# Second attention of a four-layer block: q and k projected into strips of 32 rows, scores in plain fp32 for four heads at once

**Profiler page.** One profiled execution on the slowest core, in us unless ns is written; L12 is line 12 of the kernel. 1 busy time (PEld: TensorE's weight loads), 2 busy tenths in 40 slices (PEclk: granted clock), 3 DMA queues, 4 the chain that ended last, 5 costly groups with the idle time before them and its releaser, 6 DMA issues. The chain is left out here.

```text
span 1136.3 us, 20924 instructions
## 1 busy us (share of the span) xinstructions
PE 998.8 (88%) x6998; PEld 777.0 (68%) x6998; DVE 602.3 (53%) x1782; ACT 537.3 (47%) x1019; POOL 344.0 (30%) x365
## 2 busy tenths in 40 slices
PE   2998989898989897689899999994589899889985
PEld 1766767675757574455799999994467677667764
DVE  5324253536363525539455555651357767777663
ACT  3544343434333431101366565551367777677772
POOL 1000003031303030414244444445776435631000
PEclk9999999999999998689999999996589999999997
DMA  8994000000000010143476777642221111100000
GB/s 237 103 285 169 1 20 27 30 25 33 28 11 29 11 38 1 43 161 129 130 205 213 211 216 214 211 134 79 60 62 39 34 42 37 55 18 18 0 10 19
DMA packets 79901, 96.24 MB, mean 85 GB/s; under 512 B 9024, under 2 KB 69872, under 8 KB 79840
## 3 DMA queue, kind: packets, MB, share of 16 engines
q1 hardware_dynamic: 62432, 68.60, 21.5%
q0 software_dynamic: 6144, 16.34, 4.5%
q10 hardware_dynamic: 11264, 10.49, 2.7%
HBM read 60.21 MB, written 35.64 MB: 84 GB/s over the span
## 5 line engine op out<-in xcount | busy, mean ns | idle before, releaser
L1893 ACT ACTIVATE area<-area,c_max_neg 128x256 f32<-128x256 f32 x256 | 116.5, 508 | 44.1 <-DVE c_max_neg L1820 42.7
L821 ACT ACTIVATE a_probs<-a_scores 128x1024 f32<-128x1024 f32 x64 | 65.5, 1025 | 139.4 <-PE a_sums L960 138.9
L1820 DVE CUSTOM_DVE_ANT_0 area<-c_scores,rel_bias 128x256 f32<-128x256 f32 x256 | 97.6, 419 | 63.0 <-PE c_scores L2020 43.5
L683 DVE TENSOR_SCALAR a_probs<-a_probs 128x1024 f32<-128x1024 f32 x64 | 44.4, 694 | 153.6 <-ACT a_probs L821 153.6
L2029 PE MATMUL c_turn<-ident,area 128*128 128x128 f32 x512 | 86.2, 293 | 5.8 <-ACT area L1893 5.1
L1427 PE MATMUL m_h<-m_xeT_hi,m_w_hi 128*128 128x320 f32 x256 | 80.0, 313 | 3.7 <-DVE m_xeT_lo L1287 3.7
L1160 POOL TENSOR_TENSOR m_w_lo<-m_w,m_w_hi 128x512 fp32r<-128x512 f32 x32 | 41.6, 1301 | 128.9 <-ACT m_w_hi L1314 127.5
L1428 PE MATMUL m_h<-m_xeT_lo,m_w_hi 128*128 128x320 f32 x256 | 79.6, 311 | 0.0
L1429 PE MATMUL m_h<-m_xeT_hi,m_w_lo 128*128 128x320 f32 x256 | 79.6, 311 | 0.0
L2029 PEld LDWEIGHTS c_turn<-ident,area 128*128 128x128 f32 x512 | 55.4, 144 | 34.4 <-issue 15.3
L366 POOL DMA_INDIRECT scratch_xe<-area,r_send_index x64 | 65.8, 1028 | 41.9 <-DVE r_send_index L334 24.5
(11 more groups left out here) (289 smaller groups left out, 2740.5 us busy)
## 6 DMA issues: line engine op xcount, KB each, us to landing
m_w<-in_L_ffn_w SPq DMA_DIRECT2D x96, 256.0 KB, 3.8
scratch_xe<-a_zeros SPq DMA_DIRECT2D x40, 256.0 KB, 3.5
m_xe<-scratch_xe SPq DMA_DIRECT2D x32, 256.0 KB, 2.6
scratch_oe<-m_oe ACTq DMA_DIRECT2D x32, 256.0 KB, 4.4
scratch_rel<-a_prep SPq DMA_DIRECT2D x1, 4088.0 KB, 43.1
rel_bias<-scratch_rel SPq DMA_DIRECT2D x1, 3072.0 KB, 12.6
x_all<-in_x SPq DMA_DIRECT2D x8, 256.0 KB, 3.3
a_cin<-in_ctx SPq DMA_DIRECT2D x8, 256.0 KB, 3.8
```

The source lines that it names most:

```text
L821: nc.scalar.activation(probs[:, g % 2], ps_scores[:, g % 2], ACT.Exp, scale=SC).then_inc(exp_ready, 1)
L1820: nc.vector.tensor_tensor_reduce(s_neg[:, h % 2, t, :], ps_scores[:, h % 2, t, :], rel_bias[:, h, (1 - t) * P:(1 - t) * P + S], 1.0, 3.0e3 ...
L1893: nc.scalar.activation(probs[:, h % 2, t, :], s_neg[:, h % 2, t, :], ACT.Exp, bias=max_neg[:, h % 2, t:t + 1], scale=-1.0).then_inc(probs_ ...
```

**Starting point.**

| quantity | value |
|---|---|
| median of three runs | 1144.36 us |
| profiled execution: its own time / its span | 1137.98 us / 1136.3 us |
| TensorE / VectorE / ScalarE / GpSimd busy, whole span | 88% / 53% / 47% / 30% |
| granted TensorE clock, mean | 0.947 |

**Computes.**

```python
# H = 16 heads, D = 256, DK = 16, S = 256 rows of query and of key, B = 8
def _L1_xattn_ref(query, key, value, Wq, bq, Wk, bk, Wv, bv, Wo, bo, rel):
    q, k, v = proj(query, Wq, bq), proj(key, Wk, bk), proj(value, Wv, bv)
    scores = einsum('bhqd,bhkd->bhqk', q, k) * SCALE + rel_bias(rel, s)[None]
    p = softmax(scores, axis=-1)
    x = einsum('bhqk,bhkd->bhqd', p, v)
    return x.transpose(0, 2, 1, 3).reshape(b, s, H * DK) @ Wo + bo

x = x + tanh(g_xattn[1]) * _L1_xattn_ref(_layernorm(x), ctx, ctx, ...)
x = x + tanh(g_ffn[1]) * _L1_ffn_ref(_layernorm(x), L1_ffn_weight)
```

**Modification.** Four heads share one tile of q and one of k: head j of a group lies on rows 32j to 32j + 15, its other 16 rows being zero weights. The projection writes those strips straight from weights padded to 512 columns; the stacks and their selectors are gone. Scores are plain fp32 matmuls on 16 rows. The unit of work becomes four heads by one query tile, eight units a batch. The PSUM banks are divided anew: four for scores (one per head of the unit, a single buffer), one for turned probabilities (it was two), one for the product with v, two work banks (they were three). The work that other batches need is placed in two halves of each unit.

```diff
-        l1_parts = {n: [sb(f"l1_{n}_{part}", [P, C, D], F32R) ...
+        l1_parts = {n: [sb(f"l1_{n}_{part}", [P, C, H1 * 32 if n in ("wq", "wk") else D], F32R) ...
...
+                for n in ("wq", "wk"):          # in layer1_weights, during the experts
+                    for part in range(2):
+                        nc.vector.memset(l1_parts[n][part][:].bitcast(F32), 0.0).then_inc(own_dve, 1)
...
-    WORK = 3
+    GROUPS = H // GR
+    U = GROUPS * T
+    WORK = 2
-        ps_scores = ps("scores", [P, 2, T, S])
-        ps_turn = ps("turn", [P, 2, T, S])
-        ps_o = ps("o", [P, 2, S])
+        ps_scores = ps("scores", [P, GR, 512])
+        ps_turn = ps("turn", [P, 2, T, P])
+        ps_o = ps("o", [P, 512])
-        qk2 = {n: [sb(f"{n}_{part}", [P, C, S], F32R) for part in ("hi", "lo")] for n in ("q", "k")}
-        stacked = {n: [sb(f"{n}S{i}", [P, M, S], F32R) for i in range(2)] for n in ("q", "k")}
+        strips = {n: [sb(f"{n}S{i}", [P, GROUPS, S]) for i in range(2)] for n in ("q", "k")}
-        USES = (("ctx", True, 0), ("oj0", False, 2), ("oj1", False, 2), ("k", True, 2), ("o", False, 4), ("x", True, 4), ("y", False, 6),
-                ("k0", True, 6), ("q", True, 7), ("k1", True, 8), ("q0", True, 9), ("q1", True, 10), ("v", True, 11),
-                ("x3", False, 11), ("k2", True, 12), ("ff", False, 13), ("k3", True, 14), ("q2", True, 15), ("q3", True, 15))
+        USES = (("ctx", True, 0, 0), ("kA", True, 1, 0), ("oj0", False, 1, 1), ("kB", True, 2, 0), ("oj1", False, 2, 1), ("x", True, 2, 1),
+                ("o", False, 3, 0), ("qA", True, 3, 1), ("y", False, 4, 0), ("qB", True, 5, 0), ("x3", False, 6, 0), ("v", True, 7, 0),
+                ("ff", False, 7, 1))
...
+            def bias(b, u):                      # VectorE
+                g, t = divmod(u, T)
+                dve.wait_ge(probs_ready, GR * units(b, u - 2))
+                dve.wait_ge(scores_ready, units(b, u))
+                for j in range(GR):
+                    nc.vector.tensor_tensor_reduce(s_neg[:, u % 2, j, :], ps_scores[:, j, 0:S], rel_bias[...], 1.0, 3.0e38,
+                                                   ALU.add, ALU.min, max_neg[:, u % 2, j:j + 1]).then_inc(biased, 1)
+            def slot(b, p, more, behind):        # VectorE
+                for u in range(U):
+                    copy_probs(b, 2 * u)
...
+                    if after(b, u, more):
+                        bias(*after(b, u, more))
+                    empty_banks(take, b, p, u, 0, more, behind)
+                    if more and u == 0:
+                        front(b + 1, 1 - p, 0)
+                    copy_probs(b, 2 * u + 1)
+                    empty_banks(take, b, p, u, 1, more, behind)
...
             def slot(b, p, more, behind):        # ScalarE
+                for u in range(U):
+                    copy_probs(b, 2 * u)
+                    if after(b, u, more):
+                        exps(*after(b, u, more), (0, 1))
+                    if u % T == 0 and u:
+                        parts_out(b, u // T - 1)
+                    elif u == 0 and behind:
+                        parts_out(b - 1, GROUPS - 1)
+                    empty_banks(take, b, p, u, 0, more, behind)
+                    if after(b, u, more):
+                        exps(*after(b, u, more), (2, 3))
+                    copy_probs(b, 2 * u + 1)
+                    empty_banks(take, b, p, u, 1, more, behind)
...
-            def scores(b, p, h):
-                m, at = h // 2, slice(64 * (h % 2), 64 * (h % 2) + 64)
-                pe.wait_ge(biased, T * heads(b, h - 2))
-                for t in range(T):
-                    ins = nc.tensor.matmul(ps_scores[:, h % 2, t, :], stacked["q"][p][at, m, t * P:(t + 1) * P], stacked["k"][p][at, m, :],
-                                           start=True, stop=True)
+            def scores(b, p, u):
+                g, t = divmod(u, T)
+                pe.wait_ge(biased, GR * units(b, u - 1))
+                for j in range(GR):
+                    at = slice(j * STRIP, j * STRIP + DK)
+                    ins = nc.tensor.matmul(ps_scores[:, j, 0:S], strips["q"][p][at, g, t * P:(t + 1) * P], strips["k"][p][at, g, :],
+                                           start=True, stop=True)
                 ins.then_inc(scores_ready, 1)
+            def turn_probs(b, u, k):
+                pe.wait_ge(probs_ready, GR * units(b, u - 1) + 2 * k + 2)
+                wait_copied(pe, b, 2 * u + k - 1)
+                for i in range(2):
+                    for tk in range(T):
+                        ins = nc.tensor.transpose(ps_turn[:, i, tk, :], probs[:, u % 2, 2 * k + i, tk * P:(tk + 1) * P], ident[:])
+                ins.then_inc(turned, 1)
...
             def slot(b, p, more, behind):        # TensorE
+                for u in range(U):
+                    turn_probs(b, u, 0)
+                    if u + 1 < U:
+                        scores(b, p, u + 1)
...
+                    if u % T == 0 and u:
+                        values(b, p, u // T - 1)
...
+                    for name, ahead in uses_at(u, 0, more, behind):
+                        use(name, b + 1 if ahead else b - 1, 1 - p)
+                    turn_probs(b, u, 1)
+                    for name, ahead in uses_at(u, 1, more, behind):
+                        use(name, b + 1 if ahead else b - 1, 1 - p)
```

More of the change, by code:

```diff
@@ L1123, in _ @@
                 sp.dma_start(d, r.partition_broadcast(P)).then_inc(l1_loaded, 16)
+            sp.wait_ge(b_zeroed, 1)
             for n, r in enumerate((bq1, bk1)):
-                sp.dma_start(b_cols[:, n, :], r.rearrange("(c p) -> p c", p=P), allow_slow_non_contiguous=True).then_inc(l1_loaded, 16)
+                strips = r.rearrange("(g j i) -> j i g", j=4, i=DK)
+                for j in range(4):
+                    sp.dma_start(b_cols[32 * j:32 * j + DK, n, :], strips[j], allow_slow_non_contiguous=True).then_inc(l1_loaded, 16)
             sp.dma_start(rel_bias[:], bass.AP(scratch_rel.tensor, P - 1, [[4 * P - 2, P], [P * (4 * P - 1), H1], [1, 3 * P]])).then_inc(bias_loaded, 16)
@@ L1189, in _, with strip_columns @@
             router.on_vector(dve)
[L1191 to L1201, removed]
+            def strip_columns(w):
+                return w.rearrange("p c (h i) -> p c h i", h=H1)[:, :, :, 0:DK]
             def layer1_weights():
-                dve.wait_ge(l1_loaded, 16 * 9)
+                dve.wait_ge(l1_loaded, 16 * 15)
                 nc.vector.tensor_scalar(l1_rows["wq"][:], l1_rows["wq"][:], -SCALE1, None, ALU.mult).then_inc(own_dve, 1)
@@ L1547, in xattn1 @@
          v_ready, own_front_rstd, own_late_rstd, x3_ready, x3n_ready, fin_ready) = [sem(n) for n in names]
[L1548 to L1551, removed]
+        ready = {u[0]: sem(f"{u[0]}_in_bank") for u in USES}
+        hi_out = {n: sem(f"{n}_hi_out") for n in ("ctx", "o", "x3", "x")}
         bank_free = [sem(f"bank_free{i}") for i in range(WORK)]
@@ L1566, in slots @@
             slot(B - 1, 1, False, True)
[L1568 to L1582, removed]
@@ L1585, in xattn1, with uses_at, empty_banks @@
[L1585 to L1590, removed]
+        def uses_at(u, half, more, behind):
+            return [(n, ahead) for n, ahead, at, part in USES if (at, part) == (u, half) and (more if ahead else behind)]
+        FIRST = [n for n, ahead, _, _ in USES if ahead and n[0] not in "xq"] + [n for n, ahead, _, _ in USES if ahead and n[0] in "xq"]
+        def empty_banks(take, b, p, u, half, more, behind):
+            for name, ahead in uses_at(u, half, more, behind):
+                take(name, b + 1 if ahead else b - 1, 1 - p)
@@ L1591, in heads, with after, units, groups @@
+        def after(b, u, more):
+            return (b, u + 1) if u + 1 < U else (b + 1, 0) if more else None
+        def units(b, u):
+            n = U * b + u + 1
             return max(n, 0) if isinstance(n, int) else n
-        def groups(b, h):
-            n = H // GR * b + h // GR + 1
+        def groups(b, g):
+            n = GROUPS * b + g + 1
             return max(n, 0) if isinstance(n, int) else n
[L1598 to L1603, removed]
+        def copies(b, n):
+            if n < 0:
+                b, n = b - 1, T * U + n
+            by_dve = sum(1 for m in BY_DVE if m <= n)
+            n_act, n_dve = (T * U - len(BY_DVE)) * b + n + 1 - by_dve, len(BY_DVE) * b + by_dve
@@ L1770, in take @@
                                                 ALU.subtract).then_inc(free, 1)
[L1771 to L1778, removed]
                     elif name == "v":
                         dve.wait_ge(ready["v"], b + 1)
-                        dve.wait_ge(pv_ready, groups(b - 2, H - 1))
+                        dve.wait_ge(pv_ready, groups(b - 2, GROUPS - 1))
                         nc.vector.tensor_tensor(v_cols[p][:, :, :, 0:DK], bank.rearrange("p (t h d) -> p t h d", t=T, d=DK),
@@ L1823, in copy_probs @@
[L1823 to L1827, removed]
```

(145 more changed lines are left out.)

102 lines of the change are left out of this document (40 added, 62 removed).

**Outcome.** Slower: a run takes 8.3% more time than it did.

The changed kernel took 1237.55 us, the median of four runs (1234.12 to 1247.98), against 1145.26 us for the kernel before on the same chips. The ratio is 1.083, 95% interval 1.077 to 1.089: 92 us slower.

The account below looks back on a forecast made before the run. The second attention was taken as close to TensorE-bound (35 to 37 us busy in every 40); a batch going from 38.6 to 41 us, times eight, adds 19 us, the start returns 3 to 4: 1159 us, range 1126 to 1186.

Parts of the forecast that it names:

- closed ring: Second attention, each unit: turn, scores, biases, exponentials, copy and latency in sequence, 4.3 us, or 34 us for eight units.
- TensorE has less to do: Second attention: stacking fills go, projection matmuls are added, scores get cheaper; TensorE gains 3 to 4 us per batch.
- ScalarE and VectorE 2 to 3 us each: Second attention: ScalarE and VectorE would each gain 2 to 3 us per batch.
- What stands inside it: ScalarE emptying banks between exponential pairs, about 5 us a batch; its waits for fills or VectorE front work, another 2 us.
- My 41 us: Forecast time of one batch of the second attention, 2.4 us more than the 38.6 us before.
- One turn bank: In each unit of the second attention: latency 0.15 us and the copy of the second half 0.5 us.
- The start of the stage: Start of the second attention stage: shorter chains give back 3 to 4 us.
- The other side: Second attention: fills overlap better, four strips run side by side, batch 36.5 us, total 1126 us; faster given 0.24.

**Why the prediction was wrong.**

The main cause of the 92 us: the change left one bank for turned probabilities and one set of scores, so a unit became a closed ring through three engines (TensorE, VectorE, ScalarE). Its order put the fills of the work banks, the emptying of them and the front work (VectorE's normalisation for the next batch) inside that ring. TensorE then stood idle 12.5 us a batch instead of 3.5, and with such gaps it was granted 0.79 of its clock instead of 0.99. The numbers: putting the fills and the emptying behind the ring alone brought 1237.6 to 1185.4 us (one execution; with the context load early as well, 1184.7 in four); moving the front work behind the biases too brought 1184.7 to 1166.4 us; and on the other side, one turn bank alone made the kernel before 44 us slower (1143.7 to 1188.0 us). What the single set of scores costs by itself no run shows.

- *TensorE has less to do, 3 to 4 us a batch; ScalarE and VectorE 2 to 3 us each.* Right for TensorE as work: a unit's scores took 0.65 us (I had said 0.7), and with each busy us at half clock counted half, its work fell from 34.7 to 31.1 us. Its busy time still rose from 35.0 to 40.8 us, since the granted clock fell from 0.99 to 0.79. ScalarE and VectorE gained 1.4 and 1.7 us.
- *The unit is a closed ring, of 4.3 us at least, and what stands inside it is paid.* Right, and it gave the direction: with only the order changed so that the fills and the emptying stand behind the ring, the kernel took 1185.4 us instead of 1237.6. The ring itself was priced a little high: in the kernel of 1166.4 us the shortest units took 3.8 to 4.1 us.
- *What stands inside it costs 5 us a batch and waits of another 2 us, so a batch takes 41 us.* This is the step that failed. Measured is 53.4 us: units took from 5.1 to 10.9 us, where I had 5.1 in the mean. The term put at nothing was the clock. My 41 us hold 31.5 us of TensorE's work (35.0 less 3.5) and so 9.5 us of idle time. Measured are 31.1 us of work, 12.5 of idle time, and 9.8 us more because 19.6 of the busy us ran at half clock. So the clock makes most of the 12.4 us that were missing and the idle time 3.0; I forecast idle time and priced it as if the clock stayed full. With 76 unused matmuls a batch put into the gaps, the clock was 0.92 and the half clock cost 3.6 us instead of 9.8.
- Two waits were not in the sum either. The load of the context rows had become late, 2.4 to 2.9 us on TensorE in the first unit of a batch; taking that away gained 10 to 20 us. And where the loop jumps back, once in two batches, VectorE stood still: its first bias began 3.5 us after the scores were done, and 1.8 us more passed before it read out that bias's maximum. A batch with that stand took 56.8 us, the one before it 52.5.
- *One turn bank is a latency of 0.15 us plus a copy in the ring.* Too small: alone in the kernel before it cost 44 us, 5.6 us a batch, of which 2.7 us is more idle time and 2.9 us more busy time at a clock of 0.92 in place of 0.99.
- *The start of the stage gives back 3 to 4 us.* Right for the start itself: from the first transpose to the first scores it took 30.8 us instead of 34.3. The end was not in the sum: from the last scores on the kernel took 36.2 us instead of 27.0, at a granted clock of 0.50 instead of 0.72.
- *The other side, 1126 us, if the fills overlap the ring.* Even with the fills moved out, the load early and the front work late, the kernel took 1166 us. That the banks taken from the lookahead are the reason is shown for the turn bank (44 us in the kernel before) and argued for the scores.

These parts do not add up to 92 us, and should not: the early load gained 10 to 20 us in the order of the change and nothing measurable once the order was mended. What is left of the 23 us in the best of these kernels is read, not tested: the wait of 2.6 us for a work bank in each batch, the stand of VectorE at the loop's jump (6 us on TensorE every second batch), and a clock of 0.90.

**What to carry to other kernels.**

Count the buffers on each edge of a chain that goes through several engines before counting its matmuls: a cheaper product that needs more PSUM banks takes them from the lookahead, and an in-order engine then pays in full for whatever its program puts between two steps of the ring. Put into the ring only what the ring needs, and fills, emptying and work for other batches behind it. And when a forecast contains idle time on TensorE, price its matmuls a second time at the clock that kernels with such gaps were granted.

**What the runs showed of the hardware.**

- The granted clock followed the idle time of TensorE, mixed over a batch: 9% idle, 0.99; 12% (the changed kernel with extra matmuls in its gaps), 0.92; 14% (one turn bank in the kernel before), 0.92; 18% (the best order), 0.90; 20% (fills behind the ring), 0.85, and 0.87 with the early load too; 23% (the changed kernel), 0.79. But 23% idle with the early load alone had 0.87, so the share of idle time does not settle the clock by itself.
- Four plain fp32 products on strips of 16 rows, 256 columns each, took 0.65 us together, 0.16 us each; on two blocks of 64 rows, four took 1.07 us in the first attention of the kernel before (start to start, 199.83 to 200.90), 0.27 us each. Each such product stands as two instructions in the trace.
- VectorE stood still for 3.4 to 4.0 us at the loop's jump back, with nothing in the profile that it waited for, and again for 1.8 to 2.2 us within the first bias there, in all six kernels with strips. In the kernel before the same jump showed no such gap in those batches (periods of 38.9 and 38.6 us in turn). One of the two queues that carry instructions moved 34 packets instead of 23 in the whole run (the other 39 instead of 38). That VectorE was waiting for its code fits this, but no run isolated it.
- One normalisation on VectorE took from 0.41 to 2.54 us within one run (early load and new order). Two that took 3.27 us together lay beside a GpSimd product of 3.6 us and a sum of 2.4 us. In every kernel here, those with no GpSimd product or sum beside them took 0.40 to 0.42 us. The Trainium skill (Advanced Engine Details and Errata, VectorE Performance Modes) says that the second SBUF port of VectorE is shared with GpSimd, and that GpSimd's instructions and VectorE's two-port ones block each other. The trace agrees as far as the overlap goes; that this normalisation uses both ports no run shows.
